# Scores masked and probabilities normalised on VectorE, first rows gated before they are spread, and a new order of the work

## The edit

- x is loaded in three parts, one tile of the second halves ahead of everything else. The tiles are ordered first halves, then second halves.
- The scores are written without a mask. VectorE reads them from PSUM with the mask, writes masked, negated scores to SBUF and takes the maximum, one operation a head; ScalarE takes the exponentials from SBUF.
- The normalisation goes from GpSimd to VectorE; the correction of the last rows goes from VectorE to GpSimd. 
- Keys and queries are rotated from PSUM, and ScalarE copies only the half that is not rotated.
- The late keys of a batch are handled in one group instead of two.
- The first rows are multiplied by their gates before they are spread, with an own load of the gates.
- The order of the steps is new on all engines, and so are the halves in which GpSimd makes the low weights. Groups of warm-up matmuls stand elsewhere at the start.

```diff
@@ loads
+            load("xl0", x[:, B, :], x_in[1, :, 0, :])
             load("small", small[:], small_in)
-            load("xl", x[:, 1:NT:2, :], x_in[1])
             load("mod0", wmod0[:], mod0_in)
-            load("xf", x[:, 0:NT:2, :], x_in[0])
+            load("xl1", x[:, B + 1, :], x_in[1, :, 1, :])
             load("k", wk[:], wk_in)
+            load("xf", x[:, 0:B, :], x_in[0])
@@ gates, after the wait for their store
             for b in range(B):
+                sp.dma_start(gate_r[b:P:B, :], gates_dram[b:b + 1, 0:D].to_broadcast([P // B, D])).then_inc(S["gate_ldr"], 16)
+            for b in range(B):
                 sp.dma_start(gates[:, b].rearrange("p a d -> p (a d)"), gates_dram[b:b + 1, :].to_broadcast([P, 2 * D])
@@ TensorE, scores
-                    pe.wait_ge(S["exp_done"], 2 * r - 1)
+                    pe.wait_ge(S["masked"], 2 * r - 1)
...
-                for s in range(2):
-                    pe.matmul(ps[:, ROUND_BANKS[r % 2][s], 0:2 * NK].rearrange("p (j k) -> p j k", k=NK), id16[:], mask16[:],
-                              start=True, stop=False)
...
-                                        kT[b][e, t, :], start=False, stop=j == 1)
+                                        kT[b][e, t, :], start=True, stop=True)
@@ TensorE, late keys
-            def late_probs(b, t):
+            def late_probs(b):
...
                 for q in range(NP):
-                    for s in range(2):
-                        o = ps[64 * s:64 * s + 64, AO, 8 * q:8 * q + 8].rearrange("p (a j k) -> p a j k", a=2, j=2)
-                        ins = pe.matmul(o, ident[:, P - NP + q:P - NP + q + 1].to_broadcast([P, 64]),
-                                        probs[b][:, 2 * t:2 * t + 2, s, :, P:NK], start=True, stop=True)
+                    o = ps[:, LATE_BANK[b], 0:64].rearrange("p (c q n) -> p c q n", q=NP, n=8)[:, :, q, :]
+                    ins = pe.matmul(o, ident[:, P - NP + q:P - NP + q + 1].to_broadcast([P, P]),
+                                    probs[b][:, :, :, :, P:NK].rearrange("p s r j k -> p (s r j) k"), start=True, stop=True)
@@ TensorE, order of the middle
             scores(0)
+            query_127_T()
+            modulation_late_T()
+            few_values()
+            score_difference()
+            project_v(0)
+            scores(1)
             project_v(1)
-            modulation_late_T()
-            query_127_T()
-            few_values()
-            scores(1)
-            score_difference()
+            scores(2)
+            first_rows()
+            scores(3)
+            probs_T(0)
+            spread_rows()
             project_q(1, 0)
-            scores(2)
+            probs_T(1)
             project_q(1, 1)
-            probs_T(0)
-            scores(3)
-            first_rows()
-            late_probs(0, 0)
             queries_T(1, 0)
-            probs_T(1)
-            spread_rows()
-            queries_T(1, 1)
             probs_T(2)
+            f_features(0)
             values(0, 0)
             scores(4)
...
@@ ScalarE
             def queries_in_rows(b, t):
-                act.wait_ge(S["q_ps"], 2 * b + t + 1)
-                act.copy(qrot[b][:, 8 * t:8 * t + 8, :], heads_of(ps[:, QUERY_BANK[b][t], :])).then_inc(S["q_out"], 1)
+                act.wait_ge(S["q_m"], 2 * b + t + 1)
+                act.copy(qrot[b][:, 8 * t:8 * t + 8, 0:32], heads_of(ps[:, QUERY_BANK[b][t], :])[:, :, 0:32]
+                         ).then_inc(S["q_out"], 1)
@@ ScalarE, exps
-                        ins = act.activation(probs[b][:, r % 4, s, j, :], ps[:, ROUND_BANKS[r % 2][s], NK * j:NK * j + NK], ACT.Exp,
-                                             bias=nmax[:, r, c:c + 1], accum_out=psums[:, r, c:c + 1])
+                        ins = act.activation(probs[b][:, s, r % 4, j, :], probs[b][:, s, r % 4, j, :], ACT.Exp,
+                                             bias=nmax[:, r, c:c + 1], scale=-1.0, accum_out=psums[:, r, c:c + 1])
@@ VectorE
             def maxima(r):
-                lo = ROUND_BANKS[r % 2][0]
+                if r == 0:
+                    ve.wait_ge(LD["tab"], 16)
                 ve.wait_ge(S["s_ps"], r + 1)
-                ve.tensor_reduce(nmax[:, r, :].rearrange("p (s j) -> p s j", s=2),
-                                 ps[:, lo:lo + 2, 0:2 * NK].rearrange("p s (j k) -> p s j k", k=NK), X, ALU.max,
-                                 negate=True).then_inc(S["nmax_ready"], 1)
+                first = ROUND_FIRST[r % 2]
+                for s in (first, 1 - first):
+                    for j in range(2):
+                        c = 2 * s + j
+                        ins = ve.tensor_tensor_reduce(probs[r // 4][:, s, r % 4, j, :], ps[:, ROUND_BANKS[r % 2][s], NK * j:NK * j + NK],
+                                                      tab[:, C_MASK:C_MASK + NK], -1.0, -TAKEN, ALU.add, ALU.min, nmax[:, r, c:c + 1])
+                    ins.then_inc(S["masked"], 1)
...
+            def normalise(r):
+                ve.wait_ge(S["rinv_ready"], r + 1)
+                p = probs[r // 4][:, :, r % 4]
+                w = rinv[:, r, :].rearrange("p (s j) -> p s j", s=2).unsqueeze(3).to_broadcast([P, 2, 2, NK])
+                ve.tensor_tensor(p, p, w, ALU.mult).then_inc(S["p_ready"], 1)
...
+            def gated_rows():
+                ve.wait_ge(S["rows_ps"], 1)
+                ve.wait_ge(S["gate_ldr"], 16 * B)
+                ve.tensor_tensor(rows[:], ps[:, FM, 0:D], gate_r[:], ALU.mult).then_inc(S["rows_ready"], 1)
 
             def add_first(b):
                 ve.wait_ge(S["first_ps"], B)
-                ve.wait_ge(S[f"gate_ld{b}"], 16)
-                step(ve.tensor_tensor(upd[:], ps[:, FM, D * b:D * b + D], gates[:, b, 0, :], ALU.mult))
-                ve.tensor_tensor(x[:, 2 * b, :], x[:, 2 * b, :], upd[:], ALU.add).then_inc(S["x_first"], 1)
+                ve.tensor_tensor(x[:, b, :], x[:, b, :], ps[:, FM, D * b:D * b + D], ALU.add).then_inc(S["x_first"], 1)
@@ VectorE, order of the middle (new)
+            maxima(1)
+            inverse_sums(0)
+            normalise(0)
+            maxima(2)
+            gated_rows()
+            inverse_sums(1)
+            maxima(3)
+            normalise(1)
+            add_first(0)
+            f_norm(0)
+            add_first(1)
+            rotate_q(1, 0)
+            probs_out(1)
+            inverse_sums(2)
+            inverse_sums(3)
+            normalise(2)
...
```

More of the change, by code:

```diff
@@ L65 @@
 OUT_BANKS = [AO, A2]
+LATE_BANK = [AO, A2]
 Z_KPS, Z_KD = 288, 300
-ORDER = [0, 2, 1, 3]
+LOTS = [slice(B, B + 1), slice(B + 1, B + 2), slice(0, B)]
 CHUNKS = [[0, 1, 2, 3, 4]] * 3 + [[1, 2, 3, 4, 0]]
@@ L169, in build @@
         rinv = sb("rinv", [P, 4 * B, 4])
-        probs = [sb(f"probs{b}", [P, 4, 2, 2, NK]) for b in range(B)]
+        probs = [sb(f"probs{b}", [P, 2, 4, 2, NK]) for b in range(B)]
         pT = [sb(f"pT{t}", [P, 2, 4, P]) for t in range(2)]
-        part = sb("part", [P, NP, 4])
-        fix = sb("fix", [P, NP, 4])
+        part = sb("part", [P, 2, 8, 2])
+        fix = sb("fix", [P, B, 2, 8])
         oT = [sb(f"oT{b}", [P, 8, P]) for b in range(B)]
@@ L350, in rows_127, with late_rows @@
                                  ).then_inc(S["rT_ready"], 1)
[L352 to L356, removed]
+            def late_rows(b, t):
+                gp.wait_ge(S["fix_ready"], b + 1)
+                gp.wait_ge(S["oT_ready"], 2 * b + t + 1)
+                o = oT[b][:, 4 * t:4 * t + 4, P - NP:P]
+                gp.tensor_tensor(o, o, fix[:, b, t, :].rearrange("p (q j) -> p j q", q=NP), ALU.add).then_inc(S["oT_late"], 1)
             def ln2(i):
@@ L380, in add_ffn @@
                 gp.wait_ge(S["updf_ready"], i + 1)
-                gp.tensor_tensor(x[:, ORDER[i], :], x[:, ORDER[i], :], updf, ALU.add).then_inc(S["x_done"], 1)
+                gp.tensor_tensor(x[:, i, :], x[:, i, :], updf, ALU.add).then_inc(S["x_done"], 1)
             def mix_sum(i, k):
@@ L401, in _ @@
             inverse_std(1)
+            inverse_std(2)
             turned_keys(0)
+            few_columns()
             turned_keys(1)
             value_rows(0)
+            turned_queries(0, 0)
+            value_rows(1)
             row_127()
-            value_rows(1)
-            turned_queries(0, 0)
             turned_queries(0, 1)
-            few_columns()
             even_rows()
-            low_gu(0)
-            normalise(0)
-            normalise(1)
             rows_127()
+            ln2(0)
             turned_queries(1, 0)
+            low_gu(0, 0)
+            low_gu(0, 1)
             turned_queries(1, 1)
[L417 to L420, removed]
+            ln2(1)
             f_low(0)
[L422 to L428, removed]
+            low_gu(1, 0)
+            low_gu(1, 1)
+            low_gu(2, 0)
+            late_rows(0, 0)
+            late_rows(0, 1)
+            low_gu(2, 1)
+            low_gu(3, 0)
+            low_gu(3, 1)
+            low_gu(4, 0)
+            low_gu(4, 1)
+            ln2(2)
```

(300 more changed lines are left out.)

122 lines of the change are left out of this document (54 added, 68 removed).

## The computation

```python
mod = (_silu(c) @ wmod).reshape(16, 6, 1, -1)
sa, ca, ga, sb, cb, gb = ...           # ga, gb: sign kept, size at least 0.25
h = _layernorm(x) * (1 + ca) + sa
x = x + ga * attention(h)
h = _layernorm(x) * (1 + cb) + sb
x = x + gb * ffn(h)

def attention(x):                      # 16 heads, 4 key heads, 32 + 32 features a head
    q_geo, k_geo = _rope(q_geo), _rope(k_geo)
    # first 128 rows: keys and values pooled to 2 means of 64; last 128 rows kept: 130 keys
    scores = (q_sem @ k_sem.T + q_geo @ k_geo.T) / sqrt(32) * exp(logit_scale)
    scores = where(k_pos <= pos, scores, -1e9)
    return softmax(scores) @ v2 @ Wo

def ffn(xt):                           # 128 experts, top 4, 8 basis blocks of 128
    probs = softmax(xt @ w_router); topk_w, topk_idx = ...
    basis = silu(xt @ w_gate) * (xt @ w_up)
    out = sum over the 4 experts of topk_w * scale * ((mix[expert] @ basis) @ w_down)
    return out + (silu(xt @ shared_w_gate) * (xt @ shared_w_up)) @ shared_w_down
```

## The kernel as it stood

| | |
|---|---|
| median of 3 runs | 103.19 us (103.03 to 103.31) |
| profiled execution | 103.24 us, span of the slowest core 101.0 us |
| spans of the cores | 100.0 to 101.0 us |
| PE, TensorE matmul, busy | 93.6 us, 93% |
| DVE, VectorE, busy | 63.9 us, 63% |
| ACT, ScalarE, busy | 53.5 us, 53% |
| POOL, GpSimd, busy | 51.7 us, 51% |
| PE in the chain that ended last | 67% of the span |
| granted TensorE clock | 0.999 (mean of the slowest core) |

### Its profile

How to read it: one execution, slowest core, us unless ns; L and a number is a source line. 1 busy time by engine, 2 the same in 40 slices (tenths; PEclk the granted TensorE clock), 3 DMA queues, 4 the chain that set the end, 5 groups by cost and what they waited for, 6 DMA issues and landing times.

```text
span 101.0 us, 1854 instructions; the slowest of 8 cores (100.0 to 101.0 us)
## 1 busy us (share of the span) xinstructions
PE 93.6 (93%) x568; PEld 66.5 (66%) x569; DVE 63.9 (63%) x225; ACT 53.5 (53%) x175; POOL 51.7 (51%) x82
## 2 busy tenths in 40 slices
PE   4966999999999999889998999999999999999990
PEld 1324677567845693448886578858888788888840
DVE  0454771647347979828359797766956487887821
ACT  5101636178869599495993885726033732332320
POOL 4003344235197775958089996992045460257220
PEclk9999999999999999999999999999999999999999
DMA  1779999999991730000000000000000001001002
GB/s 32 134 228 302 336 303 328 351 285 324 342 341 66 95 119 0 0 0 3 0 6 0 0 0 0 0 3 0 6 0 0 3 0 52 0 2 50 0 16 88
DMA packets 4417, 9.64 MB, mean 95 GB/s; under 512 B 436, under 2 KB 2104, under 8 KB 4280
## 3 DMA queue, kind: packets, MB, share of 16 engines
q1 hardware_dynamic: 4408, 9.53, 31.4%
HBM read 9.00 MB, written 0.53 MB: 94 GB/s over the span
## 4 chain that ended last, share of the span: by engine, by line
PE 67%; ACT 8%; DVE 8%; POOL 6%; DMA 5%; issue 3%; SPq 0%; DVEq 0%; ACTq 0%; POOLq 0%
PE ps L456 9%; PE ps L458 8%; PE ps L457 8%; PE ps L616 7%; DMA x<-in_all 5%; PE ps L790 4%; PE ps L711 4%; PE ps L656 3%; ACT probs L971 3%; POOL wgu_l L324 2%; PE ps L700 2%; PE ps L517 2%; PE ps L527 2%; PE ps L672 2%; ACT wgu_h L1001 2%
## 5 line engine op out<-in xcount | busy, mean ns | idle before, releaser
L456 PE MATMUL ps<-wgu_h,fh 128*128 128x512 f32 x40 | 17.0, 426 | 0.3 <-POOL wgu_l L324 0.3
L457 PE MATMUL ps<-wgu_l,fh 128*128 128x512 f32 x40 | 15.8, 396 | 0.0
L458 PE MATMUL ps<-wgu_h,fl 128*128 128x512 f32 x40 | 15.8, 395 | 0.0
L1043 ACT ACTIVATE wmod<-ps 128x256 f32<-128x256 f32 x20 | 7.4, 387 | 12.4 <-PE ps L458 12.4
L971 ACT ACTIVATE probs<-ps,nmax 128x130 f32<-128x130 f32 x32 | 11.3, 367 | 3.0 <-DVE nmax L1303 2.9
L1386 DVE SCALAR_TENSOR_TENSOR wmod<-wmod,ps 128x256 f32<-128x256 f32 x20 | 8.3, 417 | 6.1 <-ACT wmod L1043 5.8
L324 POOL TENSOR_TENSOR wgu_l<-wgu_in,wgu_h 128x1024 fp32r<-128x1024 f32 x5 | 11.9, 2402 | 0.0
L355 POOL TENSOR_TENSOR probs<-probs,rinv 128x520 f32<-128x520 f32 x8 | 8.4, 1055 | 5.2 <-DVE rinv L1309 5.2
L1396 DVE SCALAR_TENSOR_TENSOR wmod<-wmod,w,ps 128x128 f32<-128x128 f32 x32 | 9.7, 345 | 0.6
L456 PEld LDWEIGHTS ps<-wgu_h,fh 128*128 128x128 f32 x40 | 7.5, 189 | 1.8 <-issue 0.4
L458 PEld LDWEIGHTS ps<-wgu_h,fl 128*128 128x128 f32 x40 | 7.5, 188 | 1.8
(11 more groups left out here) (192 smaller groups left out, 196.1 us busy)
## 6 DMA issues: line engine op xcount, KB each, us to landing
wgu_in<-in_all SPq DMA_DIRECT2D x5, 512.0 KB, 17.1
wq<-in_all SPq DMA_DIRECT2D x2, 512.0 KB, 8.7
wmod<-in_all SPq DMA_DIRECT2D x1, 1024.0 KB, 11.5
wo<-in_all SPq DMA_DIRECT2D x2, 512.0 KB, 14.8
x<-in_all SPq DMA_DIRECT2D x2, 256.0 KB, 5.8
wmod<-in_all SPq DMA_DIRECT2D x1, 512.0 KB, 6.0
gates<-gates_rows SPq DMA_DIRECT2D x2, 256.0 KB, 4.8
out<-x SPq DMA_DIRECT2D x4, 128.0 KB, 1.7
```

What stands on the lines that cost most here:

```text
L456: pe.matmul(out_, lh, rh, start=start, stop=False)
L457: pe.matmul(out_, lh, rl, start=False, stop=False)
L458: return pe.matmul(out_, ll, rh, start=False, stop=stop)
```

## Timing with the edit

The edit cost 6.7% of the run time.

The change made the kernel slower: 110.19 us median (109.80 to 110.61, 4 runs) against 103.25 us of the kernel before, a ratio of 1.067 (95% interval 1.062 to 1.073). The forecast was 104.1 us, and its range ended at 106.0. An execution can fall into a slower state, in which a die shows a lower clock and is over 1% longer; such executions are left out of the times of the experiments.

The account below looks back on a forecast made before the run. TensorE's instruction stream was taken to set the time from about 11 us on. Gains of minus 4 us, a stop of plus 4 and VectorE waits of plus 1 gave 104.1 us, between 101.8 and 106.0 us.

Parts of the forecast that it names:

- The load back lands at about 34 us: Gates' return from DRAM: the new, smaller load lands at about 34 us, its issue at 31.52 us as before.
- a stop of about 4 us: TensorE at the spreading of the rows, waiting for VectorE's product with the gates: about 4 us, nearly all of the gain.
- The arrival of TensorE: TensorE gets to the spreading at about 30 us, as two query projections of the second batch now stand behind it.
- Behind the bulk loads in the queue: Store of the gates, issued at 24.95 us, lay behind the bulk loads, so the load back was issued only at 31.52 us.
- The gains: On TensorE: mask matmuls removed 1.8 us, late-key matmuls 1.1 us less, gaps of 1.2 us perhaps closed; about 4 us.
- 1 us of new waits for VectorE outside the stop: TensorE waits for products of VectorE, nearly full from 35 to 62 us, behind the stop: 1 us added.
- VectorE's load: VectorE's added work: masking 5.5 us more in eight rounds, eight normalisations 5.5 us, some 4 us moved elsewhere.
- "Slower": Whole kernel: the changed kernel takes longer than before, given a chance of 0.61.
- the way to the other side: TensorE reaches the spreading only at 32 to 33 us, so the stop overlaps waits already there: 101.7 us.

## Afterwards

### Why the forecast had the right cause and too small a size

- **The main cause, outright.** The changed kernel multiplies the first rows by their gates before it spreads them, and on the slowest core the gates come back from DRAM only at 37.0 us. VectorE, in its fixed order, stood at this product from 29.3 us, and TensorE stood at the spreading for 7.0 us. With the product made from a tile that was already there, so that the first rows are not scaled by their gates, and nothing else altered, the kernel took 101.26 us. That is 2.6% less than the kernel before (103.84 us in the same measurement), where the changed kernel took 6.7% more (110.19 against 103.25 us). The difference, 0.974 against 1.067, is 9.7 us. The forecast named this wait as its main cost.
- **"The load back lands at about 34 us", a stop of about 4 us: the term that failed.** The arrival of TensorE was put at 30 us and was 30.6 us. On the slowest core the landing was put 3 us too early. The store of the gates landed at 32.5 us instead of 31.5, and from the issue of the load back to its data it took 4.5 us, where the forecast left 2.5 us; each of its two parts of 64 KB took 3.9 us. The kernel before had a row for it: its loads of 256 KB from the same DRAM rows took 4.8 us. The stop was 7.0 us, 3 us more than the term. The forecast gave one landing for all cores, and the time is that of the slowest. On four of the eight cores the gates were there at 34.0 to 34.4 us, as forecast, and TensorE stood for 4.2 to 5.0 us; on the other four they came at 35.9 to 37.0 us.
- **The clock: a term that was missing.** On the slowest core TensorE's granted clock fell from 2.4 to 1.2 GHz after it had stood for a little over 2 us, and stayed there until about 43 us, over 5 us after TensorE was at work again. With 24 dummy matmuls in the stop the pieces behind it took 1.10 and 1.88 us instead of 2.05 and 3.62, and the kernel was 2.4 us faster although the gates came no earlier. 7.0 and 2.4 make 9.4 of the 9.7 us. The missing term counts where the landing was right, too: on the four cores whose gates came at 34 us the span is 3.6 to 5.5 us longer than in the kernel before, where the forecast added up to 1 us, and the clock was at half until 37.6 to 41 us. The Trainium skill, "TensorE: Matmul & The Clock Gate", section "What's actually happening", calls the throttled state the default that activity releases. The trace of this stop agrees, with these 2.4 us; stops of 2.05 and 2.37 us in other kernels left the clock at 2.4 GHz.
- **"Behind the bulk loads in the queue": right.** With the late weight loads moved behind the gates in the queue, the store landed by 26.4 us instead of 32.5, the stop shrank to 2.05 us on the slowest core and was gone on five others, and the kernel took 102.73 us, a ratio of 0.988 (0.980 to 0.996) to the kernel before, with everything computed. The Trainium skill, "DMA: Bandwidth & Descriptors", section "Queues, rings and completion order", says that each DMA engine takes the descriptors of a ring in order; the trace agrees, since a store of 4 KB in all issued at 24 us landed only when the loads ahead of it had.
- **The gains: right in sum.** The forecast counted 4 us of gain and 1 us of new waits for VectorE outside the stop, 3 us in all. The kernel without the wait gained 2.6 us. The single gains were not tried one by one. In the trace, the late-key matmuls gave less than assumed: two groups of 0.37 us instead of two of 0.15, beside four of 0.34 before. The masking cost VectorE less: four operations in 0.86 us a round instead of 1.4.
- **VectorE's load: near in sum, by errors that cancel.** The forecast added 5.5 us for masking, 5.5 us for normalising and took 4 us off, 7 us in all; VectorE's busy time rose by 5.4 us. Masking added about 1.3 us (8 rounds of 0.86 us in place of 5.6 us of maxima), and the normalisations took 7.9 us. They took 0.70 us with GpSimd idle and 1.3 to 1.6 us beside GpSimd's low weight halves, and TensorE waited 0.84 us for one of them. The Trainium skill, "SBUF — State Buffer", section "Who interferes with whom", says that a VectorE operation with two SBUF inputs contends with a GpSimd operation that reads SBUF, over shared ports that are an exclusive lock. The trace agrees: the masking operations, with one input from PSUM, kept their 0.28 us.
- **"Slower", from the stop, was the right side; the way to the other side did not come.** That way was a time of 101.7 us, if the scores had to wait for masks and TensorE reached the spreading only at 32 to 33 us; it was there at 30.6 us.
- **What stays open.** With only the gated rows added to the kernel before, in its old order, two runs took 106.96 and 108.41 us against 103.84. On the slowest core the gates were there in time. Its trace shows 1.5 us of TensorE waiting for the product in VectorE's order, 2.2 us of waiting behind a small addition that GpSimd's work held up, and the low clock after it; on another core of the same run TensorE stood for 3.3 us at the spreading, in part for the gates. These were read from the trace, not taken apart by runs. Nor was it tried why the broadcast load of 64 KB takes 2.4 us on one core and up to 5.6 us on another, or which parts of the change bring the 2.6% that the kernel without the wait gained.

### What to carry to other kernels

A step that needs data from a round trip through DRAM belongs, in every engine's order, behind the landing that the profile of the kernel before shows, on the core where it comes last; if it is moved up, the store must also be moved up in its queue, ahead of the bulk loads that are not needed yet. Price a long stop of TensorE at more than its length, by the pieces behind it at the low clock: here 7.0 us of stop cost 2.4 us more. In a fixed order that is tuned tightly, a shift of 1.5 us can move a small VectorE operation with two SBUF inputs under a long GpSimd one and cost more than the shift, so look at what will run beside what.

### What the hardware showed that was not expected

- The granted clock did not come back with the work: in the changed kernel TensorE was at work again from 37.6 us, and the clock was at 1.2 GHz until about 43 us. The length of a stop alone did not tell whether it fell: it fell behind one of 1.63 us and stayed up behind one of 2.37 us.
- An addition of eight elements a partition took 0.17 us in one order and 2.13 us in another, where it started 0.24 us behind a GpSimd operation of 2.35 us.
- A load of two parts of 64 KB, each one DRAM row broadcast to 64 partitions, took 2.4 to 3.9 us from issue to landing on the eight cores of the changed kernel, and up to 5.6 us with the late loads behind it in the queue. Stores of 128 KB took 1.7 us.
- Beside each other both engines can lose: in the kernel without the wait the normalisations of 0.70 us took 1.32 and 1.56 us, and one of GpSimd's low-half operations, 1.31 us in the median there, took 1.74 us.
